# A two-layer gated cross-attention kernel with another order of steps on every engine

## The diff under test

The lists `PE`, `ACT`, `DVE`, `POOL` and `PE_BANKS` are replaced by others that hold the same steps; the code of the steps, the transfers and the buffers stay. The lists of TensorE, VectorE and GpSimd are shown; those of ScalarE and the banks change in the same way.

```diff
 PE = """
-    kT1.0.5 kT1.0.0 kT1.0.1 kT1.0.2 kT1.0.3 kT1.0.4 kT1.0.7 wsum kT1.1.7 cnT.0 v1.1.0 lnT.0 v1.0.1 cnT.1 qk0.3 qk0.0
-    qk0.1 qk0.2 lnT.1 v0.0 v0.1 qk0.4 qk0.5 qkT0.0 qkT0.1 qk0.6 qkT0.2 qkT0.3 S0.0 qk0.7 S0.1 qkT0.4 v0.2 v0.3 v1.1.1
-    qkT0.5 v1.2.0 qkT0.7 qkT0.6 v1.3.0 v1.3.1 P0T.0 S0.2 P0T.1 S0.3 pv0.0.0 pv0.0.1 v1.4.1 y0.0 P0T.2 v1.5.0 P0T.3
-    v1.5.1 pv0.1.0 pv0.1.1 v1.6.0 y0.1 v1.6.1 v1.7.0 xqT.0 v1.7.1 h0.0.1 h0.0.2 h0.0.3 h0.0.0 v1.2.1 v1.4.0 kT1.1.2
-    zT.0.1 v1.0.0 kT1.1.4 kT1.1.1 kT1.1.3 kT1.1.6 kT1.0.6 kT1.1.5 kT1.1.0 zT.0.0 xqT.1 zT.0.2 zT.0.3 h0.1.3 h0.1.2
-    h0.1.1 s2b.0 h0.1.0 f0.0 zT.1.0 zT.1.1 zT.1.3 xT1.0 qT1.0.5 qT1.0.1 zT.1.2 qT1.0.2 qT1.0.3 s2b.1 qT1.0.4 qT1.0.6
-    qT1.0.7 qT1.0.0 f0.1 S1.0 S1.1 S1.3 xT1.1 S1.2 qT1.1.4 qT1.1.5 P1T.0 qT1.1.0 P1T.1 qT1.1.1 qT1.1.2 qT1.1.3 P1T.2
-    qT1.1.6 P1T.3 qT1.1.7 pv1.0 S1.4 P1T.4 P1T.5 P1T.7 S1.5 pv1.2 P1T.6 P1T.8 pv1.1 P1T.9 S1.6 P1T.11 P1T.10 S1.7 y1.0
-    pv1.3 P1T.12 y1.1 P1T.14 y1.2 P1T.15 P1T.13 y1.3 pv1.4 pv1.5 y1.4 xT3.0 pv1.6 gate.0 pv1.7 y1.6 y1.7 cwT.0 U.0.0
-    cwb.0.1 y1.5 G.0.0 cwb.0.2 G.0.1 cwb.0.3 U.0.1 cwb.0.4 G.0.2 f1.0.0 U.0.2 f1.0.1 G.0.3 f1.0.2 U.0.3 cwb.0.5
-    cwb.0.6 G.0.4 U.0.4 xT3.1 G.0.5 G.0.6 gate.1 U.0.5 U.0.6 G.1.0 U.1.0 cwb.0.8 cwb.0.7 f1.0.3 cwT.1 f1.0.4 U.0.7
-    cwb.1.2 cwb.1.4 G.0.7 U.0.8 G.0.8 G.1.2 U.1.2 cwb.1.1 cwb.1.3 cwb.1.5 cwb.1.6 f1.0.5 G.1.1 f1.0.6 U.1.3 f1.1.0
-    G.1.5 f1.0.7 U.1.1 f1.0.8 G.1.3 G.1.4 U.1.4 U.1.5 f1.1.1 G.1.6 f1.1.2 U.1.6 f1.1.3 cwb.1.7 f1.1.4 cwb.1.8 f1.1.5
-    U.1.7 G.1.7 G.1.8 f1.1.6 U.1.8 f1.1.7 f1.1.8
+    kT1.0.1 kT1.0.7 kT1.0.0 kT1.0.3 kT1.0.5 kT1.0.2 lnT.0 kT1.1.2 cnT.0 v1.3.0 qk0.2 qk0.3 qk0.0 qk0.1 lnT.1 cnT.1
+    v0.1 v1.3.1 qk0.5 qk0.4 qkT0.3 qkT0.2 qk0.7 qk0.6 qkT0.1 S0.1 qkT0.0 v0.3 S0.0 qkT0.5 qkT0.4 v1.0.1 v0.0 S0.2
+    qkT0.7 P0T.1 wsum qkT0.6 v0.2 P0T.0 S0.3 pv0.0.0 pv0.0.1 v1.5.0 y0.0 v1.2.1 P0T.2 kT1.1.7 P0T.3 v1.7.1 pv0.1.0
+    pv0.1.1 v1.1.1 y0.1 v1.1.0 xqT.0 v1.0.0 h0.0.0 h0.0.1 h0.0.2 kT1.1.3 h0.0.3 v1.6.0 v1.2.0 xqT.1 kT1.1.5 kT1.1.1
+    v1.6.1 kT1.1.4 zT.0.2 h0.1.2 v1.4.1 zT.0.3 v1.7.0 zT.0.1 kT1.0.4 h0.1.1 kT1.1.6 zT.1.2 h0.1.3 v1.5.1 h0.1.0
+    kT1.0.6 zT.0.0 v1.4.0 kT1.1.0 zT.1.1 s2b.0 zT.1.3 f0.0 zT.1.0 s2b.1 xT1.0 qT1.0.1 qT1.0.5 qT1.0.3 f0.1 qT1.0.7
+    qT1.0.4 qT1.0.6 qT1.0.0 qT1.0.2 S1.1 S1.2 xT1.1 S1.0 qT1.1.2 qT1.1.0 qT1.1.1 qT1.1.7 qT1.1.5 qT1.1.6 S1.3 P1T.1
+    qT1.1.4 P1T.2 qT1.1.3 P1T.0 P1T.3 S1.4 pv1.1 S1.5 pv1.0 y1.1 P1T.4 P1T.5 y1.0 P1T.7 P1T.6 pv1.2 pv1.3 P1T.8 S1.6
+    P1T.9 S1.7 y1.3 P1T.11 y1.2 P1T.10 pv1.4 pv1.5 P1T.13 P1T.12 y1.4 pv1.6 P1T.15 xT3.0 y1.5 P1T.14 gate.0 pv1.7 y1.6
+    y1.7 cwT.0 G.0.0 cwb.0.1 cwb.0.2 cwb.0.4 cwb.0.7 cwb.0.5 cwb.0.8 U.0.0 G.0.2 U.0.2 G.0.1 U.0.1 cwb.0.3 f1.0.0
+    G.0.5 G.0.3 U.0.3 G.0.4 U.0.4 U.0.5 xT3.1 cwb.0.6 f1.0.1 gate.1 G.0.8 G.0.6 U.1.0 U.0.6 U.0.8 G.1.0 cwT.1 f1.0.2
+    G.0.7 f1.0.3 cwb.1.4 cwb.1.1 cwb.1.8 cwb.1.3 U.0.7 f1.0.4 G.1.1 f1.0.5 U.1.1 cwb.1.2 cwb.1.6 cwb.1.7 cwb.1.5
+    f1.0.6 G.1.4 f1.0.7 G.1.2 f1.0.8 U.1.4 G.1.3 f1.1.0 G.1.7 U.1.3 U.1.2 f1.1.1 U.1.7 U.1.6 f1.1.2 G.1.5 f1.1.3 U.1.5
+    f1.1.4 G.1.6 f1.1.5 G.1.8 f1.1.6 U.1.8 f1.1.7 f1.1.8
 """
...
 DVE = """
-    stats.0.0 stats.0.1 gq mask wabs cnorm.0 xnorm.0.0 cnorm.1 xnorm.0.1 wquant ssr.0 ssr.1 ssr.2 ssr.3 nqk.0 nqk.1
-    ssr.4 nqk.2 nqk.3 ssr.5 ssr.6 max0.0 nqk.4 sub0.0 max0.1 ssr.7 sub0.1 nqk.5 nqk.7 nqk.6 sum0.0 rcp0.0 sum0.1
-    rcp0.1 max0.2 sub0.2 max0.3 sub0.3 sum0.2 rcp0.2 sum0.3 rcp0.3 x1.0 stats.1.0 quant.0 x1.1 stats.1.1 conv.0.1
-    conv.0.2 zz.0.1 conv.0.0 amc.0.1 conv.0.3 quant.1 zz.0.0 zz.0.2 zz.0.3 amc.0.0 amc.0.2 amc.0.3 am2.0 conv.1.3
-    conv.1.2 zq.0 conv.1.1 x2.0 conv.1.0 stats.2.0 zz.1.0 zz.1.1 zz.1.3 xnorm.2.0 amc.1.0 amc.1.1 amc.1.3 zz.1.2
-    amc.1.2 am2.1 zq.1 x2.1 stats.2.1 max1.0 max1.1 sub1.0 xnorm.2.1 sum1.0 sub1.1 rcp1.0 max1.2 sum1.1 sub1.2 rcp1.1
-    max1.3 max1.4 sum1.2 sub1.3 sub1.4 rcp1.2 sum1.3 max1.5 rcp1.3 sub1.5 sum1.4 max1.7 sum1.5 sub1.7 rcp1.4 rcp1.5
-    max1.6 sub1.6 sum1.7 sum1.6 rcp1.7 rcp1.6 max1.8 max1.9 sub1.8 sub1.9 sum1.8 sum1.9 rcp1.8 rcp1.9 max1.10 max1.11
-    sub1.11 sub1.10 sum1.11 rcp1.11 sum1.10 rcp1.10 max1.12 max1.13 sub1.12 sub1.13 sum1.12 max1.14 rcp1.12 sub1.14
-    x3.0 max1.15 sum1.14 sub1.15 rcp1.14 sum1.13 rcp1.13 sum1.15 x3.1 rcp1.15 x3.2 x3.3 stats.3.0 xnorm.3.0 x3.4
-    router.0 x3.6 x3.7 xs.0.1 x3.5 stats.3.1 xs.0.2 hid.0.0 xnorm.3.1 hid.0.1 xs.0.3 hid.0.2 xs.0.4 hid.0.3 xs.0.5
-    xs.0.6 hid.0.4 router.1 hid.0.5 xs.0.7 hid.0.6 xs.0.8 xs.1.2 hid.0.7 hid.0.8 xs.1.1 xs.1.3 hid.1.0 xs.1.5 hid.1.2
-    xs.1.4 out.0 xs.1.6 hid.1.1 hid.1.3 hid.1.4 hid.1.5 hid.1.6 xs.1.7 xs.1.8 hid.1.7 hid.1.8 out.1
+    stats.0.0 stats.0.1 mask gq xnorm.0.0 cnorm.0 xnorm.0.1 cnorm.1 wabs ssr.2 ssr.3 ssr.0 ssr.1 nqk.3 nqk.2 ssr.5
+    ssr.4 nqk.1 nqk.0 ssr.7 ssr.6 max0.1 nqk.5 sub0.1 nqk.4 max0.0 sum0.1 sub0.0 rcp0.1 nqk.7 nqk.6 sum0.0 rcp0.0
+    max0.2 wquant sub0.2 max0.3 sub0.3 sum0.2 rcp0.2 sum0.3 x1.0 rcp0.3 stats.1.0 quant.0 x1.1 stats.1.1 quant.1
+    conv.0.2 conv.0.3 zz.0.2 conv.0.1 zz.0.3 amc.0.2 zz.0.1 conv.1.2 amc.0.1 amc.0.3 zz.1.2 conv.0.0 conv.1.1 zz.0.0
+    conv.1.3 amc.0.0 zz.1.1 am2.0 zz.1.3 amc.1.1 zq.0 conv.1.0 x2.0 zz.1.0 stats.2.0 amc.1.0 amc.1.2 amc.1.3 am2.1
+    xnorm.2.0 zq.1 x2.1 stats.2.1 xnorm.2.1 max1.2 max1.3 sub1.2 sub1.3 max1.1 sub1.1 max1.0 sum1.2 sum1.1 sub1.0
+    rcp1.1 rcp1.2 max1.5 sum1.3 sum1.0 rcp1.3 rcp1.0 max1.7 max1.4 sub1.5 max1.6 sub1.4 sub1.7 sub1.6 sum1.4 sum1.5
+    rcp1.4 sum1.6 max1.10 sum1.7 rcp1.5 rcp1.6 rcp1.7 max1.8 max1.9 sub1.8 sub1.9 max1.11 x3.1 sum1.8 sum1.9 rcp1.8
+    rcp1.9 sub1.10 sub1.11 x3.0 sum1.10 sum1.11 max1.13 rcp1.11 rcp1.10 sub1.13 max1.14 max1.12 sum1.13 x3.3 rcp1.13
+    sub1.12 max1.15 x3.2 sum1.12 rcp1.12 sub1.15 stats.3.0 sum1.15 rcp1.15 sub1.14 xnorm.3.0 x3.4 sum1.14 rcp1.14 x3.5
+    router.0 x3.6 x3.7 stats.3.1 xs.0.2 xs.0.1 hid.0.0 hid.0.2 xs.0.5 xs.0.3 xs.0.4 hid.0.1 hid.0.3 xnorm.3.1 hid.0.4
+    xs.0.8 xs.0.6 hid.0.5 router.1 xs.0.7 hid.0.6 xs.1.1 hid.0.7 hid.0.8 xs.1.3 hid.1.0 xs.1.4 xs.1.2 hid.1.1 out.0
+    xs.1.7 hid.1.4 hid.1.3 xs.1.6 hid.1.2 xs.1.5 hid.1.7 hid.1.5 xs.1.8 hid.1.6 hid.1.8 out.1
 """
 POOL = """
-    consts1 consts0 consts2 rstd.0.0 rstd.0.1 biases xb.0.0 xb.0.1 rq.0 rq.1 rq.2 rq.3 norm0.0 norm0.1 norm0.2 norm0.3
-    rstd.1.0 rstd.1.1 xb.1.0 rstd.2.0 xb.1.1 rstd.2.1 norm1.0 norm1.1 norm1.2 norm1.3 norm1.4 norm1.5 norm1.7 norm1.6
-    norm1.8 norm1.9 norm1.11 norm1.10 norm1.12 norm1.14 norm1.13 norm1.15 rstd.3.0 rstd.3.1
+    consts0 consts2 rstd.0.0 consts1 rstd.0.1 biases xb.0.0 xb.0.1 rq.1 rq.0 rq.2 rq.3 norm0.1 norm0.0 norm0.2 norm0.3
+    rstd.1.0 rstd.1.1 xb.1.0 rstd.2.0 xb.1.1 rstd.2.1 norm1.1 norm1.2 norm1.0 norm1.3 norm1.4 norm1.5 norm1.7 norm1.6
+    norm1.8 norm1.9 norm1.11 norm1.10 norm1.13 norm1.12 rstd.3.0 norm1.15 norm1.14 rstd.3.1
 """
...
```

More of the change, by code:

```diff
@@ L16 @@
+    G.0.7 f1.0.3 cwb.1.4 cwb.1.1 cwb.1.8 cwb.1.3 U.0.7 f1.0.4 G.1.1 f1.0.5 U.1.1 cwb.1.2 cwb.1.6 cwb.1.7 cwb.1.5
+    f1.0.6 G.1.4 f1.0.7 G.1.2 f1.0.8 U.1.4 G.1.3 f1.1.0 G.1.7 U.1.3 U.1.2 f1.1.1 U.1.7 U.1.6 f1.1.2 G.1.5 f1.1.3 U.1.5
+    f1.1.4 G.1.6 f1.1.5 G.1.8 f1.1.6 U.1.8 f1.1.7 f1.1.8
 """
 ACT = """
-    kT1_out.0.5 kT1_out.0.0 kT1_out.0.1 gates kT1_out.0.2 kT1_out.0.3 kT1_out.0.4 kT1_out.0.7 kT1_out.1.7 cnT_out.0
-    v1_out.1.0 lnT_out.0 v1_out.0.1 cnT_out.1 sq.3 sq.0 sq.1 sq.2 lnT_out.1 v0_out.0 v0_out.1 sq.4 sq.5 qkT0_out.0
@@ L20 @@
[L20 to L33, removed]
+    kT1_out.0.1 kT1_out.0.7 kT1_out.0.0 kT1_out.0.3 gates kT1_out.0.5 kT1_out.0.2 lnT_out.0 kT1_out.1.2 cnT_out.0
@@ new lines @@
+    v1_out.3.0 sq.2 sq.3 sq.0 sq.1 lnT_out.1 cnT_out.1 v0_out.1 v1_out.3.1 sq.5 sq.4 qkT0_out.3 qkT0_out.2 sq.7 sq.6
+    qkT0_out.1 qkT0_out.0 v0_out.3 exp0.1 qkT0_out.5 qkT0_out.4 v1_out.0.1 exp0.0 v0_out.0 qkT0_out.7 P0T_out.1
+    qkT0_out.6 v0_out.2 P0T_out.0 oT0_out.0.0 exp0.2 oT0_out.0.1 exp0.3 v1_out.5.0 v1_out.2.1 P0T_out.2 kT1_out.1.7
+    P0T_out.3 v1_out.7.1 oT0_out.1.0 oT0_out.1.1 v1_out.1.1 v1_out.1.0 xqT_out.0 v1_out.0.0 yb.0.0 yb.0.1 yb.0.2
+    kT1_out.1.3 yb.0.3 v1_out.6.0 v1_out.2.0 xqT_out.1 th0.0.2 kT1_out.1.5 kT1_out.1.1 th0.0.3 v1_out.6.1 kT1_out.1.4
@@ new lines @@
+    th0.0.1 yb.1.2 v1_out.4.1 v1_out.7.0 th0.1.2 kT1_out.0.4 yb.1.1 kT1_out.1.6 th0.0.0 yb.1.3 v1_out.5.1 th0.1.1
+    yb.1.0 kT1_out.0.6 th0.1.3 v1_out.4.0 kT1_out.1.0 th0.1.0 xT1_out.0 qT1_out.0.1 qT1_out.0.5 qT1_out.0.3
+    qT1_out.0.7 qT1_out.0.4 qT1_out.0.6 qT1_out.0.0 qT1_out.0.2 xT1_out.1 exp1.2 exp1.3 qT1_out.1.2 qT1_out.1.0 exp1.1
+    qT1_out.1.1 qT1_out.1.7 qT1_out.1.5 exp1.0 qT1_out.1.6 P1T_out.1 qT1_out.1.4 P1T_out.2 qT1_out.1.3 P1T_out.0
+    P1T_out.3 exp1.4 exp1.5 exp1.6 oT1_out.1.0 oT1_out.1.1 exp1.7 oT1_out.0.1 oT1_out.0.0 P1T_out.4 exp1.8 P1T_out.5
@@ new lines @@
+    exp1.9 P1T_out.7 P1T_out.6 oT1_out.2.1 exp1.10 exp1.11 P1T_out.8 oT1_out.3.1 oT1_out.3.0 oT1_out.2.0 P1T_out.9
```

(4 more changed lines are left out.)

## The computation

```python
x = x + tanh(g_xattn[0]) * attn0(ctx, layernorm(x), mask)   # 2 heads of 64, normed q and k, softmax
x = x + tanh(g_ffn[0])   * ffn0(layernorm(x))               # quantized 128->512, conv over 3 tokens, silu, quantized 512->128
x = x + tanh(g_xattn[1]) * attn1(layernorm(x), ctx)         # 16 heads of 64, softmax over the 64 context tokens
x = x + tanh(g_ffn[1])   * moe(layernorm(x))                # 8 experts, 2 per token, and a shared one
```

## Baseline

| | |
|---|---|
| median of three executions | 220.47 us |
| profiled execution, its own time | 221.83 us |
| span of its profile | 220.0 us |
| TensorE matmuls busy | 192.2 us (87%) |
| VectorE busy | 158.9 us (72%) |
| ScalarE busy | 101.0 us (46%) |
| GpSimd busy | 56.8 us (26%) |
| mean granted TensorE clock | 0.958 |

### Profiler output for the unedited kernel

One profiled execution on the slowest core, in us unless ns is written; L12 is line 12 of the kernel. 1 busy time (PEld: TensorE's weight loads), 2 busy tenths in 40 slices (PEclk: granted clock), 3 DMA queues, 4 the chain that ended last, 5 costly groups with the idle time before them and its releaser, 6 DMA issues.

```text
span 220.0 us, 5127 instructions
## 1 busy us (share of the span) xinstructions
PE 192.2 (87%) x2086; PEld 129.2 (59%) x2086; DVE 158.9 (72%) x385; ACT 101.0 (46%) x187; POOL 56.8 (26%) x69
## 2 busy tenths in 40 slices
PE   0899599999999933699699888999999999999993
PEld 0448587586544512555564777989856446475662
DVE  1599656576699998947979999733679767759532
ACT  2279455676697542144159766528331322213120
POOL 7784665332200002300433744501020000000000
PEclk9999979999999995699979999999999999999998
DMA  6970000000300500000000000000000000001001
GB/s 190 341 230 1 0 3 3 3 0 3 107 3 0 215 0 0 1 0 3 3 3 0 3 6 3 0 7 4 0 0 3 0 0 0 3 0 48 1 0 48
DMA packets 3369, 6.80 MB, mean 31 GB/s; under 512 B 305, under 2 KB 1810, under 8 KB 3346
## 3 DMA queue, kind: packets, MB, share of 16 engines
q1 hardware_dynamic: 2624, 5.42, 7.7%
q10 hardware_dynamic: 722, 1.06, 1.6%
HBM read 5.95 MB, written 0.52 MB: 29 GB/s over the span
## 4 chain that ended last, share of the span: by engine, by line
PE 59%; DVE 26%; DMA 4%; POOL 3%; issue 3%; ACT 2%; ACTq 1%; DVEq 0%; POOLq 0%
PE bank L856 51%; PE bank L852 8%; DMA x<-in_x_dram 4%; DVE xn L591 3%; DVE yz L745 2%; DVE yz L715 2%; POOL rq L415 2%; DVE yz L717 2%; DVE rr L778 2%; DVE layer L773 2%; DVE nm L761 2%; DVE stats L611 1%; DVE yz L747 1%; ACT layer L535 1%; DVE x L755 1%
## 5 line engine op out<-in xcount | busy, mean ns | idle before, releaser
L856 PE MATMUL bank<-v,wc 128*128 128x512 f32 x64 | 31.8, 605 | 0.0
L578 ACT ACTIVATE yz<-bank 128x512 f32<-128x512 f32 x18 | 10.7, 597 | 34.5 <-PE bank L856 26.7
L856 PEld LDWEIGHTS bank<-w,yz 128*128 128x128 f32 x144 | 18.4, 191 | 7.2 <-issue 6.3
L856 PE MATMUL bank<-ctxT,wc 96*128 96x512 f32 x32 | 16.5, 666 | 6.2 <-DMA wc<-in_wc_dram 6.2
L852 PE MATMUL bank<-ident,layer 128*128 128x128 f32 x104 | 16.9, 290 | 5.3 <-DVE layer L669 2.6
L434 POOL TENSOR_TENSOR layer<-layer,rr 128x512 f32<-128x512 f32 x16 | 16.4, 1042 | 19.0 <-DVE rr L782 19.0
L856 PE MATMUL bank<-w,yz 128*128 128x128 f32 x144 | 19.5, 279 | 0.0
L839 DVE TENSOR_TENSOR yz<-yz,bank 128x512 f32<-128x512 f32 x18 | 12.2, 684 | 9.8 <-PE bank L856 7.2
L852 PEld LDWEIGHTS bank<-ident,layer 128*128 128x128 f32 x104 | 12.2, 147 | 11.9 <-issue 7.2
L856 PE MATMUL bank<-xT,w_q 128*128 128x512 f32 x32 | 15.7, 614 | 0.7 <-issue 0.7
L856 PE MATMUL bank<-w_o,layer 128*128 128x128 f32 x128 | 15.8, 278 | 0.4 <-ACT layer L554 0.4
(11 more groups left out here) (143 smaller groups left out, 381.3 us busy)
## 6 DMA issues: line engine op xcount, KB each, us to landing
wc<-in_w_dram SPq DMA_DIRECT2D x2, 576.0 KB, 4.2
wc<-in_wc_dram SPq DMA_DIRECT2D x2, 384.0 KB, 7.7
w<-in_w_dram SPq DMA_DIRECT2D x1, 576.0 KB, 3.7
x<-in_x_dram ACTq DMA_DIRECT2D x2, 256.0 KB, 6.7
w<-in_w_dram SPq DMA_DIRECT2D x1, 512.0 KB, 9.0
w_q<-in_wq_dram SPq DMA_DIRECT2D x1, 512.0 KB, 11.1
w_o<-in_wo_dram SPq DMA_DIRECT2D x1, 512.0 KB, 11.8
out_dram<-xq SPq DMA_DIRECT2D x2, 256.0 KB, 2.3
```

The source lines that it names most:

```text
L578: done(act.activation(sl[:, i % 3, :], ps("G", g, e)[:, :], ACT.Silu), *step)
L856: return pe.matmul(out, lhsT, rhs, start=start, stop=stop, skip_group_check=True)
```

## Forecast, written ahead of the run

TensorE sets the end but waits on VectorE up to about 110 us; only such idle time and slowed matmuls can be gained. Gains of 8 to 12 us before attention 1, nothing after, gave 211 us, range 204 to 218 us.

## Measured

Change in run time: -3.9%.

The changed kernel takes 212.11 us (median of four executions, 210.73 to 214.13), beside 220.19 us for the kernel before on the same chip. The ratio is 0.9606, with a 95% interval of 0.951 to 0.970. It compares the means of fast executions, so it stands for 8.7 us: one of the four executions of the changed kernel, 214.13 us, was in a slower state and counts in the median alone. The profiled execution took 213.36 us; its span is 211.6 us, 8.4 us less than before.

A forecast was written before the change was run, and what follows sets the result against it.

The forecast's parts named there:

- The weight quantization is out of the way of the first scores, 3.0 us: Start: quantization, 3.0 us on VectorE directly ahead of the sums of squares, moves behind the first scores into softmax waits.
- The slow normalization beside GpSimd's input returns 2 us: Start: the last normalization, 3.18 us beside GpSimd's biased input, now comes before that overlap, which may return 2 us.
- The feed-forward part's new order is worth 3 to 5 us, and its clock 1 to 2 us: Feed-forward part: earlier second-half quantization and moved projections win back 3 to 5 us of waits, higher clock 1 to 2.
- Nothing is gained in attention 1 and the experts: From attention 1 on: VectorE busy 13.56 of 14 us, TensorE without gaps behind it, so no gain counted, none lost.
- The slower way out: Attention 1: VectorE waits, early expert broadcasts starve TensorE; 12 us or more lost, 223 us; slower by over 0.5%: 0.10.

## Afterwards

### Why the total was right and three of its terms were not

The prediction was 211 us; 212.11 us was measured. **The gain has two parts: ahead of attention 1, the weight quantization left the way to the first scores (put back, the kernel took 3.2 us longer); from attention 1 on, TensorE waits less in attention 1 and runs the expert matmuls in less time (3.2 us).** With the new lists only ahead of attention 1 the kernel took 0.984 of the time before (3.6 us less, 95% interval 1.7 to 5.5), and with the new lists only from attention 1 on 0.985 (3.2 us less, 0.5 to 5.9); the whole change took 0.961 (8.7 us).

*The weight quantization is out of the way of the first scores, 3.0 us: right.* The prediction read from the trace that VectorE quantized the weights for 3.0 us directly ahead of the sums of squares, with the first softmax's waits free to take it. With only the weight sums and the quantization put back in front, the changed kernel's first scores started 3.45 us later and the kernel took 3.2 us longer. That is almost all of the part that lies ahead of attention 1.

*The slow normalization beside GpSimd's input returns 2 us: wrong.* The overlap does slow VectorE, but the new order only let the next normalization fall into it: 2.98 us instead of 1.03 us. So the first scores came 3.5 us earlier and not 4 to 5 us. With GpSimd held back until the normalizations were done, the four instructions together took 1.04 us and the first scores came another 1.5 to 1.8 us earlier, but the time stayed the same (0.961): the lead was gone by the end of the feed-forward part. The Trainium skill, "SBUF — State Buffer", section "Who interferes with whom", says that VectorE in a two-port mode and GpSimd share a pair of ports and that the second to issue blocks until the first has finished, while a VectorE instruction with one SBUF input outside those modes is not held. By that rule, the trace agrees: beside GpSimd two of the normalization's four instructions took 1.28 and 1.31 us instead of 0.31 us, about as long as GpSimd's two additions (1.36 and 1.26 us), and the absolute sums took 0.67 us in both cases.

*The feed-forward part's new order is worth 3 to 5 us, and its clock 1 to 2 us: wrong, and the larger miss.* The prediction counted on 3 to 5 us of TensorE's 9.3 us of waits on VectorE there. These waits are 8.3 us after the change, and the clock from 78 to 90 us was 0.64 after 0.66. With that part put back into its old order the kernel took 0.960 of the time before, the same as the whole change (0.961). The stretch became longer (51.8 to 53.7 us) with 2.3 us more work of TensorE in it: four more projections that depend on inputs alone, less one block of scores. TensorE's idle time in it fell from 12.2 to 10.2 us, but it is 10.3 us with the old order too, so this is not the order's doing; what the moved projections are worth by themselves was not tried. That VectorE's work sets the length of this part is likely, as VectorE is busy 43.8 us of the stretch in both kernels, but not shown: it idles 8 us of it before and 10 us after. The new order also set a new wait: the second half's values were ready at 93.4 us, but the down-projection started at 95.7 us, behind six query matmuls that ran mostly at the lower clock level (4.68 us for six, where six in a row took 2.74 us at a granted clock of 1.00 in attention 1 before).

*Nothing is gained in attention 1 and the experts: wrong.* The prediction saw VectorE busy 13.56 of 14 us there and stopped. It overlooked a row of the same trace: TensorE waited four times, 2.5 us in all, for GpSimd's normalization of the probabilities, and 0.4 us for ScalarE. These waits are there with the old lists in attention 1 and gone with the new ones, whichever lists stand ahead. By the timeline, output projections now stand between the transposes: the first one runs at 121.54 us instead of 135.43 us (before, then after).

```profile
135.43 2.05 PE L856 MATMUL bank<-w_o,layer 128*128 128x128 f32 x16
121.54 2.05 PE L856 MATMUL bank<-w_o,layer 128*128 128x128 f32 x16
```

That they are what fills the waits, and make room for one more of them ahead of the experts, is read from this and was not tried by moving them alone. In the experts TensorE runs without gaps, as the prediction says (busy 56.09 of 56.09 us), but the order still counts: with the old order put back, the stretch takes 54.55 us instead of 52.95 us. Of these 1.6 us, the 16 broadcasts of routing weights are 0.8 us, as a single one holds TensorE for 0.31 us and one in a row of six for 0.23 us, and the gate and up matmuls 1.0 us (31.7 to 30.7 us busy), with 0.2 us the other way. In the times alone (0.965 and 0.961) the two orders are not apart.

*The slower way out,* that attention 1 would lose 12 us because VectorE, saturated, would wait and the early broadcasts would starve TensorE, did not come: that stretch shrank from 49.2 to 48.2 us with one output projection of 1.9 us and one score block of 1.1 us more in it.

So the total held by luck. Of the 8 to 12 us that the prediction put ahead of attention 1, 3.6 us came; the feed-forward part's 4 to 7 us did not come from its order, and the 2 us of the slow normalization stayed lost. In their place the stages from attention 1 on, counted at nothing, gave 3.2 us alone and 5.1 us on top of the rest.

### What to carry to other kernels

The waits of one engine on another are not time that a new order must win back: here 9.3 us of waits on VectorE, busy 43.8 of 51.8 us, gave nothing that could be measured for another order, and 2.5 us of waits on GpSimd, which was busy 17.7 of 49.2 us, went away. A step that is needed late but stands early on the critical engine can be worth its whole length if the place it moves to has idle time: 3.0 us of quantization were worth 3.2 us at the end. When an overlap slows an instruction, ask which instruction will stand beside the other engine's work after the move. Before two orders are compared by the length of a stretch, count the steps that each has in it. And a total can hold while its terms miss: put the parts of a change back one at a time.

### What the runs showed of the hardware

VectorE's normalization of four tiles (128x96, float32) took 1.03 us alone and 2.98 us beside two GpSimd additions (1.36 and 1.26 us): two of its four instructions took 1.28 and 1.31 us, the other two 0.32 us. A VectorE reduction of 128x512 took 0.67 us beside GpSimd and without it. Behind a stretch in which TensorE was busy 4.65 of 12 us (78 to 90 us, granted clock 0.64), its matmuls ran at the lower level of its clock (granted 0.50, 1.2 of 2.4 GHz) from 91.21 to 94.60 us although they came back to back. The first six query matmuls of attention 1 took 4.68 us there and 5.38 us in the kernel with GpSimd held back, and the ten behind them 4.51 us in both, at a granted clock of 1.00. Sixteen small bf16 matmuls (24x128 by 24x512) between float32 ones kept TensorE busy 5.1 us when six stood singly and the rest in rows of two to four, and 4.3 us when all but two stood in rows of four and six.
